# Second layer of an eight-core AdaLN kernel: projections with the normalisation in the weights, two-part queries and keys, attention by query group

**Profile.** How to read it: one execution, slowest core, us unless ns; L and a number is a source line. 1 busy time by engine, 2 the same in 40 slices (tenths; PEclk the granted TensorE clock), 3 DMA queues, 4 the chain that set the end, 5 groups by cost and what they waited for, 6 DMA issues and landing times.

```text
span 314.0 us, 4833 instructions; the slowest of 8 cores (307.8 to 314.0 us)
## 1 busy us (share of the span) xinstructions
PE 235.8 (75%) x1656; PEld 153.8 (49%) x1656; DVE 205.3 (65%) x641; ACT 152.7 (49%) x280; POOL 88.6 (28%) x103
## 2 busy tenths in 40 slices
PE   1357679999594269861766779877769999989983
PEld 0135555644232042750755742323357888767761
DVE  1899966566714730049974766869576677787873
ACT  3257247254232420203476788988634555645450
POOL 5358152642501013012221005857730000400000
PEclk9999979999779558995555757999987999999996
DMA  6999800005107970034000002546300440000000
GB/s 152 300 341 342 287 4 2 2 0 204 65 1 225 280 298 2 2 80 140 1 0 0 3 0 54 145 107 189 116 0 0 116 153 3 1 0 2 0 0 33
DMA packets 9287, 28.66 MB, mean 91 GB/s; under 512 B 1128, under 2 KB 3624, under 8 KB 8240
## 3 DMA queue, kind: packets, MB, share of 16 engines
q1 hardware_dynamic: 9264, 28.36, 28.7%
HBM read 28.08 MB, written 0.28 MB: 90 GB/s over the span
## 4 chain that ended last, share of the span: by engine, by line
DVE 38%; PE 37%; ACT 10%; issue 6%; DMA 4%; POOL 3%; SPq 0%; DVEq 0%; ACTq 0%
PE pair L1842 6%; DVE STATS L925 6%; PE pair L1544 4%; PE pair L1853 4%; DVE PROB L1373 4%; PE pair L1553 3%; PE pair L1656 3%; DVE PROB L1270 3%; ACT HPART L885 3%; DVE MV L934 3%; DVE HPART L1367 2%; PE pair L1674 2%; PE pair L1775 2%; DMA X<-in_x 2%; POOL RSTD L569 2%
## 5 line engine op out<-in xcount | busy, mean ns | idle before, releaser
L1842 PE MATMUL pair<-FTPART,WPART 128*128 128x512 f32 x192 | 50.8, 404 | 0.4 <-DVE RL L1324 0.4
L651 POOL TENSOR_TENSOR WPART<-WG,WPART 128x512 fp32r<-128x512 f32 x24 | 31.1, 1321 | 69.1 <-ACT WPART L896 36.5
L569 POOL TENSOR_TENSOR RSTD<-VAR,HALF 128x4 f32<-128x4 f32 x25 | 26.4, 1057 | 73.9 <-DVE VAR L939 73.9
L1842 PEld LDWEIGHTS pair<-FTPART,WPART 128*128 128x128 f32 x192 | 37.5, 196 | 8.7 <-issue 0.4
L885 ACT ACTIVATE HPART<-PROB 128x512 fp32r<-128x512 f32 x32 | 20.3, 634 | 32.8 <-DVE PROB L1373 32.8
L860 ACT ACTIVATE PROB<-pair 128x1024 f32<-128x1024 f32 x34 | 32.4, 1028 | 6.0 <-PE pair L1775 4.3
L1367 DVE TENSOR_TENSOR HPART<-PROB,HPART 128x512 fp32r<-128x512 f32 x32 | 23.3, 729 | 16.3 <-ACT HPART L885 15.4
L1853 PE MATMUL pair<-HPART,WPART 128*128 128x512 f32 x96 | 28.7, 408 | 3.7 <-DVE HPART L1367 3.6
L1270 DVE TENSOR_TENSOR PROB<-PROB,MASK 128x128 f32<-128x128 f32 (+1 forms) x34 | 22.1, 674 | 6.2 <-ACT PROB L860 6.2
L1775 PE MATMUL pair<-PROB,VQ 128*32 128x512 f32 (+15 forms) x256 | 19.7, 421 | 6.9 <-DVE PROB L1270 6.7
L1373 DVE TENSOR_TENSOR PROB<-pair,PROB 128x512 f32<-128x512 f32 x32 | 21.9, 684 | 2.6 <-PE pair L1842 2.6
(11 more groups left out here) (245 smaller groups left out, 447.0 us busy)
## 6 DMA issues: line engine op xcount, KB each, us to landing
W<-in_w SPq DMA_DIRECT2D x4, 2048.0 KB, 22.4
LATE<-in_w SPq DMA_DIRECT2D x4, 2048.0 KB, 12.2
WG<-in_wg SPq DMA_DIRECT2D x8, 256.0 KB, 3.0
WG<-in_wu SPq DMA_DIRECT2D x8, 256.0 KB, 3.4
WG<-in_wd SPq DMA_DIRECT2D x8, 256.0 KB, 4.3
VQ<-shares SPq DMA_DIRECT2D x8, 256.0 KB, 3.5
X<-in_x SPq DMA_DIRECT2D x4, 256.0 KB, 8.4
WMOD<-in_wmod SPq DMA_DIRECT2D x2, 384.0 KB, 17.6
```

What stands on the lines that cost most here:

```text
L569: rstd = pool.tensor_tensor(RSTD[:, g, :], VAR[:, g, :], HALF[:, :], ALU.pow)
L651: i = pool.tensor_tensor(WPART[1][:, m % RING, k, :], WG[:, m % 2, k, :], WPART[0][:, m % RING, k, :], ALU.subtract)
L1842: i = pe.matmul(bank, WPART[w][:, m % RING, k, P * c:P * (c + 1)], FTPART[f][:, :], start=(step == 0), stop=(step == 2))
```

**Starting point.**

| what | value |
|---|---|
| median of 3 runs | 323.1 us (316.31 to 323.9) |
| the profiled execution's own time | 315.73 us |
| its span, core 2, the slowest | 314.0 us |
| spans of the eight cores | 307.8 to 314.0 us |
| busy: PE, DVE, ACT, POOL | 235.8, 205.3, 152.7, 88.6 us |
| second layer's normalisation and projections | 137.5 to 185.5 us of the span |
| attention units | 185.5 to 224.4 us |
| own tiles between attention and experts | 224.5 to 235.2 us |
| experts | 235.2 us to the end |

**Task.**

```python
def _L1_attn_ref(x, ln_w, ln_b, w_qkv, w_out):
    mu = jnp.mean(x, axis=-1, keepdims=True)
    var = jnp.mean(jnp.square(x - mu), axis=-1, keepdims=True)
    xn = (x - mu) * jax.lax.rsqrt(var + LN_EPS) * ln_w + ln_b
    q, k, v = map(to_heads, jnp.split(xn @ w_qkv, 3, axis=-1))   # 8 heads of 8
    q = _l2norm(q)                      # t * rsqrt(sum(t * t) + 1e-12)
    k = _l2norm(k)
    sim = jnp.einsum('bhid,bhjd->bhij', q, k) * 8.0
    sim = jnp.where(causal_mask, sim, jnp.finfo(sim.dtype).min)
    attn = jax.nn.softmax(sim, axis=-1)
    o = jnp.einsum('bhij,bhjd->bhid', attn, v)
    return o.transpose(0, 2, 1, 3).reshape(b, n, -1) @ w_out

# second layer; x comes from the first one
h = _layernorm(x, axis=-1) * (1 + ca) + sa
x = x + ga * _L1_attn_ref(h, ...)
h = _layernorm(x, axis=-1) * (1 + cb) + sb
x = x + gb * _L1_ffn_ref(h, ...)        # router, top 2 of 8, silu(x @ wg) * (x @ wu) @ wd
```

**Change tried.** Weights: the second normalisation's centring is multiplied into the projection weights (WK), so the projection gives centred columns next to the products for values and keys; ScalarE takes the variance from squares of those 128 columns, and VectorE scales values, keys and own queries with it out of PSUM and adds a constant row C4. The second statistics pass and the ScalarE pass that made ZA go. The own queries' tokens are picked by four matmuls with SELECT in each group. Queries and keys are split in two parts in 32-bit format (3 products of 8 in 32 rows for a head), turned as 32-bit blocks, and scores are fp32r matmuls. An attention unit is now one key tile (or two on the diagonal), all eight heads and 128 own queries: 36 units, of which 12 have a mask. The own tile of a query group is turned, joined, normalised and turned again between later units; only the last one comes after attention. Order lists for each engine are new.

```diff
+SUMS_TURNED = (5, 16, 26)
+OUTPUT_TURNED = (7, 18, 28)
+JOINED = (9, 20, 30)
+INPUTS_TURNED = (15, 25, 34)
+ROUTED = (18, 29)
+SUMMED = (4, 12, 24)
+OUTPUT_NORMED = (13, 24, 33)
+INPUTS = (16, 27, 35)
...
+def width(u, kt):
+    return P - DIAG * max(kt - GT * UNITS[u][0], 0)
+def blocks(u):
+    _, tiles = UNITS[u]
+    return [(kt, width(u, kt), sum(QH * width(u, k) for k in tiles[:n])) for n, kt in enumerate(tiles)]
...
+            rest_of_weights(0)
+            rest_of_weights(1)
+            own_rsqrt(0)
+            rest_of_weights(2)
+            own_rsqrt(1)
+            rest_of_weights(3)
+            second_part_of_input(0)
+            rest_of_weights(4)
+            own_rsqrt(2)
+            second_part_of_input(1)
+            rest_of_weights(5)
+            rest_of_weights(6)
+            second_part_of_input(2)
+            own_rsqrt(3)
+            second_part_of_input(3)
...
+            act.wait_ge(s_wqkv, 16)
+            act.activation(LNWQKV, WQKV, ACT.Copy, scale=COLS[:, LNW:LNW + 1])
+            act.activation(LNBS, COLS[:, LNB:LNB + 1].to_broadcast([P, P]), ACT.Copy).then_inc(s_fold, 1)
+            act.wait_ge(s_folds, 1)
+            act.activation(WK[:, 0:INNER], BANK[5][:, 0:INNER], ACT.Copy)
+            act.activation(WK[:, INNER + P:], BANK[5][:, INNER:3 * INNER], ACT.Copy)
+            act.activation(C4, BANK[5][:, 3 * INNER:6 * INNER], ACT.Copy).then_inc(s_fold, 1)
...
+            def modulated(g):
                 act.wait_ge(s_ztr1, g + 1)
+                act.activation(HT1[:, GW * g:GW * (g + 1)], BANK[2 + g % 2], ACT.Identity, bias=MODC[:, 4:5], scale=MODC[:, 3:4])
+                act.activation(HTO[:, own(g)], BANK[5][:, 0:P], ACT.Identity, bias=MODC[:, 4:5], scale=MODC[:, 3:4])\
+                    .then_inc(s_ft, 1)
+            def deviations(g):
                 act.wait_ge(s_qkv, g + 1)
+                if g == 0:
+                    act.wait_ge(s_const, 3 + E1 + 2)
+                for t in range(GT):
+                    act.activation(CENTRED[:, t, :], BANK[t // 2][:, 2 * P * (t % 2):2 * P * (t % 2) + P], ACT.Square,
+                                   accum_out=VAR2[:, g, t:t + 1])
+                act.activation(CENTRED[:, GT, :], BANK[4][:, INNER:P + INNER], ACT.Square, accum_out=VAR2[:, g, GT:])\
+                    .then_inc(s_var2, 1)
+                act.wait_ge(s_var2, 2 * g + 1)
+                act.activation(RSTD2[:, g, :], VAR2[:, g, :], ACT.Sqrt, bias=EPSL[:, :], scale=1.0 / P).then_inc(s_var2, 1)
...
+            def squares(g):
+                act.wait_ge(s_kq, 2 * g + 2)
+                act.activation(NKQ[:, g, 0:GT].rearrange("p t (h d) -> p (t h) d", d=DH), keys(g), ACT.Square)
+                act.activation(NKQ[:, g, GT], QO[:, g, :], ACT.Square).then_inc(s_square, 1)
...
             def root(g):
                 act.wait_ge(s_sum, g + 1)
                 act.activation(INV[:, g], SUMS[:, g], ACT.Sqrt, bias=EPS[:, :]).then_inc(s_root, 1)
...
+            def first_parts(g):
+                act.wait_ge(s_nkq, 2 * g + 2)
+                if g == 0:
+                    act.wait_ge(s_const, 3 + E1 + 5)
+                to = KS[:, g].rearrange("p t h (k d) -> p (t h) k d", d=DH)[:, :, 0:TERMS:2, :]
+                of = NKQ[:, g, 0:GT].rearrange("p t (h d) -> p (t h) d", d=DH).unsqueeze(2)
+                act.activation(to, of.to_broadcast(list(to.shape)), ACT.Copy)
+                for s in range(SIDES):
+                    to = query_side(g, s, slice(0, 2))
+                    of = NKQ[:, g, GT].rearrange("p (a s d) -> p s a d", s=SIDES, d=DH)[:, s].unsqueeze(2)
+                    i = act.activation(to, of.to_broadcast(list(to.shape)), ACT.Copy)
+                i.then_inc(s_hi, 1)
+            def keys_turned(g):
+                act.wait_ge(s_kt, g + 1)
+                act.activation(KPAIR[:, :, GW * g:GW * (g + 1)], PAIRS[3][:, :, :], ACT.Copy).then_inc(s_ktc, 1)
+            def first_part_of_input(t):
+                act.wait_ge(s_etr, t + 1)
+                act.activation(FTPART[0][:, own(t)], e_turned(t), ACT.Identity, bias=MODC[:, 1:2], scale=MODC[:, 0:1])\
+                    .then_inc(s_ft, 1)
+            act.wait_ge(s_modc, 4)
+            modulated(0)
...
+            modulated(0)
+            modulated(1)
+            deviations(0)
+            modulated(2)
+            squares(0)
+            deviations(1)
+            root(0)
+            modulated(3)
+            first_parts(0)
+            squares(1)
+            deviations(2)
+            root(1)
+            keys_turned(0)
+            first_parts(1)
+            squares(2)
+            deviations(3)
+            root(2)
+            keys_turned(1)
+            first_parts(2)
+            squares(3)
+            root(3)
             act.preload_act_table(ACT.Exp)
...
                 if u >= 4:
                     act.wait_ge(s_pv, u - 3)
                 act.wait_ge(s_s, u + 1)
...
+            def second_norm1(g):
+                normalise("d1", g, x_at(g), lambda t: ZA[:, GT * g + t, :])
+            def keys_and_values(g):
+                dve.wait_ge(s_var2, 2 * g + 2)
+                dve.reciprocal(RSTD2[:, g, :], RSTD2[:, g, :]).then_inc(s_kq, 1)
+                dve.wait_ge(s_kq, 2 * g + 1)
+                for t in range(GT):
+                    kv = BANK[t // 2][:, 2 * P * (t % 2) + P:2 * P * (t % 2 + 1)]
+                    dve.scalar_tensor_tensor(out=values(GT * g + t), in0=kv.rearrange("p (h d) -> p h d", d=DH),
+                                             scalar=RSTD2[:, g, t:t + 1],
+                                             in1=C4[:, INNER:].rearrange("p (h d) -> p h d", d=DH),
+                                             op0=ALU.mult, op1=ALU.add)
+                dve.scalar_tensor_tensor(out=QO[:, g, :], in0=BANK[4][:, 0:INNER], scalar=RSTD2[:, g, GT:], in1=C4[:, 0:INNER],
+                                         op0=ALU.mult, op1=ALU.add).then_inc(s_kq, 1)
...
+            def unit_length(g):
                 dve.wait_ge(s_root, g + 1)
...
+                dve.reciprocal(INV[:, g], INV[:, g]).then_inc(s_nkq, 1)
+                dve.wait_ge(s_nkq, 2 * g + 1)
+                inv = INV[:, g, 0:GT].rearrange("p t h -> p (t h)").unsqueeze(2)
+                dve.tensor_tensor(NKQ[:, g, 0:GT].rearrange("p t (h d) -> p (t h) d", d=DH), keys(g),
+                                  inv.to_broadcast([P, GT * HEADS, DH]), ALU.mult)
+                dve.tensor_tensor(NKQ[:, g, GT].rearrange("p (h d) -> p h d", d=DH), QO[:, g, :].rearrange("p (h d) -> p h d", d=DH),
+                                  INV[:, g, GT].unsqueeze(2).to_broadcast([P, HEADS, DH]), ALU.mult).then_inc(s_nkq, 1)
...
+            def second_parts(g):
+                dve.wait_ge(s_hi, g + 1)
+                ks = KS[:, g].rearrange("p t h (k d) -> p (t h) k d", d=DH)
+                dve.tensor_tensor(ks[:, :, 1, :], NKQ[:, g, 0:GT].rearrange("p t (h d) -> p (t h) d", d=DH), ks[:, :, 0, :], ALU.subtract)
+                nq = NKQ[:, g, GT].rearrange("p (a s d) -> p s a d", s=SIDES, d=DH)
+                dve.tensor_tensor(query_slots(g, slice(2, 3))[:, :, :, 0, :], nq, query_slots(g, slice(0, 1))[:, :, :, 0, :],
+                                  ALU.subtract).then_inc(s_lo, 1)
+            def queries_turned(g):
+                dve.wait_ge(s_qtr, g + 1)
+                dve.tensor_copy(QPAIR[:, g].rearrange("p s q n -> p (s q n)"), BANK[5]).then_inc(s_qtc, 1)
...
+            second_norm1(1)
+            spread_added(3)
+            second_norm1(2)
+            keys_and_values(0)
+            second_norm1(3)
+            squares_summed(0)
+            keys_and_values(1)
+            unit_length(0)
+            squares_summed(1)
+            second_parts(0)
+            keys_and_values(2)
+            unit_length(1)
+            queries_turned(0)
+            squares_summed(2)
+            second_parts(1)
+            keys_and_values(3)
+            unit_length(2)
+            queries_turned(1)
+            squares_summed(3)
+            second_parts(2)
+            unit_length(3)
+            queries_turned(2)
+            second_parts(3)
+            queries_turned(3)
...
             def masked(u):
                 dve.wait_ge(s_p, u + 1)
...
+                for kt, w, at in blocks(u):
+                    first = PROB[:, u % 4, :, at:at + QH * w].rearrange("p b (x i) -> p b x i", i=w)[:, :, :, 0:DIAG]
+                    mask = MASK[:, :].unsqueeze(1).unsqueeze(1).to_broadcast(list(first.shape))
+                    i = dve.tensor_tensor(first, first, mask, ALU.mult)
+                i.then_inc(s_pm, 1)
...
+            def summed(g):
+                dve.wait_ge(s_pv, ENDS[g])
+                dve.tensor_copy(OTS[:, :, own(g)], sums(g).rearrange("p (q n) -> p q n", q=QUADS)).then_inc(s_ots, 1)
...
+            def output_stats(g):
+                dve.wait_ge(s_y, g + 1)
+                dve.bn_stats(STATS[:, 0, g, :], joined_output(g)).then_inc(LNS["e"]["stats"], 1)
```

(191 more changed lines are left out.)

472 lines of the change are left out of this document (145 added, 327 removed).

**Outcome.** New time over old: 1.094, so slower.

The changed kernel takes 347.9 us, the median of 5 runs (345.8 to 355.3); beside it the kernel before took 318.3 us. The ratio is 1.094, with a 95% interval of 1.088 to 1.101: the change makes the kernel 9% slower. The profiled execution has a span of 346.1 us on core 2, also the slowest core before.

A forecast was written before the change was run, and what follows sets the result against it. The prediction took a loop through the engines' queues before attention to bound the change: 316 us, plus 20 for that stretch, minus 2.5 for the tail, attention and experts unchanged, gives about 333 us, range 316 to 348 us.

The forecast's parts named there:

- The loop: Second layer's first stretch: projection of group g+1 waits behind turned keys of g-1; first exponential 15 to 29 us later.
- A round: One pass from projection through turned keys to the next projection in the first stretch, priced at 14 to 16 us.
- Scaling and unit length: Within a round: reciprocal and five scalings out of PSUM 2.1 us, unit length 1.1 us.
- squares and root: Within a round: five squares and a root on ScalarE, 2.5 us.
- 20 us more for this stretch: Norms, projections and turned keys before attention: 20 us added to the total.
- Attention, the step that failed: Attention units: 32 full and four half exponentials instead of 34 full ones, so about the same length.
- The clock: TensorE in the first stretch: clock was 0.55 and should stay low, as it has gaps.
- The tail: Between attention and experts: one own tile remains instead of four, routing product leaves the path; 10.7 us become about 8.
- The sum: Whole kernel: 316 + 20 - 2.5 = about 333 us; slower by over 2% given 0.70.

**Why the prediction was right in direction and wrong in size.**

- **Main cause.** The kernel became 29.7 us slower for two causes of like size. The stretch of norms, projections and turned keys grew from 48.0 to 62.8 us, because TensorE's queue holds each later projection behind turned keys that depend, through the queues of ScalarE and VectorE, on the projection before. Attention grew from 38.9 to 55.5 us: 8.7 us are the calls that finish the core's own tiles between its units, and the other 8 us are units that TensorE bounds when its clock is low (0.77 on average, 0.92 before). With both gone, the calls put behind attention and one core at clock 1.00, attention took 38.6 us.
- **The loop, right.** The prediction followed a loop of projection, squares, scaling, unit length, parts, turned keys, next projection, and put the first exponential 15 to 29 us later; it came 17.9 us later (203.4 against 185.5 us), 14.8 of them within the stretch. Moving two projections ahead of the turned keys, with nothing else changed, brought the stretch from 62.8 to 53.1 us and the kernel from 347.9 to 337.0 us.
- **A round, a little too long.** I priced a round of this loop at 14 to 16 us; the chain of waits shows 11.9 us. Scaling and unit length together took 2.5 us (177.67 to 180.12) instead of 2.1 and 1.1, and squares and root 1.7 us (175.91 to 177.65) instead of 2.5. My estimate of 20 us more for this stretch was 5 us too high.
- **Attention, the step that failed.** I counted ScalarE's exponentials, 32 full and four half ones against 34, and held the attention stage to its old length. That takes ScalarE as the bound also after the change. ScalarE's busy time indeed stayed (35.9 us against 33.7), but it now waited 16.8 us for scores. A unit costs TensorE 1.00 us at full and 1.73 us at half clock, against 1.03 us for its exponential, and 0.77 was the clock granted on average, 0.92 before. TensorE has 845 instructions there instead of 386, as a value matmul now takes at most 128 columns and before took up to 512; its weight loads grew from 11.2 to 34.7 us. I had no price for TensorE's unit in the sum at all, and none for the own tiles' calls, which I moved in between the units at no cost.
- **What the 16.6 us are made of.** With the own tiles finished behind the last unit attention took 46.8 us at the same clock of 0.77, so 8.7 us are the calls between units: their matmuls and the in-order queues of VectorE and TensorE that stand still for them. The other 8 us go with the clock of TensorE. In one execution of that kernel the eight cores took between 46.8 us at 0.77 and 38.6 us at 1.00, where ScalarE was busy for 34.6 and TensorE for 35.4 us; the kernel before took 38.9 us. The low clock is thus what puts TensorE on top. It does not carry the calls: with them in place one core at a clock of 0.93 still took 50.4 us. 32-bit score operands are part of TensorE's price: with bf16 ones attention was 1.5 to 3.9 us shorter, though the whole kernel was not. That handovers alone bind it is not borne out: in both clocks the score and value pieces of a unit follow each other without a gap, outside the waits at the calls.
- **The clock, not settled.** The prediction said that it would stay low in the first stretch since TensorE has gaps there (it was 0.68, before 0.60), and asked nothing about attention. With the gaps filled by idle matmuls the slowest core showed no higher clock there (0.66) and little more in attention (0.75 and 54.7 us), but six other cores had 0.73 to 0.75 there and 0.87 to 0.93 in attention, which took 50.4 to 53.0 us. The kernel took 348.8 us all the same. With half of the value products left out the clock fell to 0.50 to 0.53 on all cores. What sets it was not found; the kernel before had 1.00 on all cores in attention from about 10 us on.
- **The tail, right.** I gave the one own tile left between attention and experts 8 us instead of 10.7 and named GpSimd's queue; it took 7.9 us. GpSimd came to the last root 1.3 us after its input was there (263.34 to 264.66), behind the seventh expert's weights.
- **The sum.** I added 20 us for the first stretch and took off 2.5 for the tail. The term of attention, 0 instead of 16.6, is the miss; 5 us too many in the first stretch hid a part of it, by luck. The total of 333 us also started from 316 us, the fast end of the times before.

TensorE's busy time has to be read with care here. The Trainium skill, page "Trainium Kernel Development and Optimization", section "Performance Expectations", calls matmul busy time a bad metric for the distance to the roofline, as matmuls are pipelined. The traces agree that it misleads, here by the clock: with half of the value products left out, TensorE's busy time in attention rose from 50.3 to 54.3 us, as the clock was 0.50 instead of 0.77. The length of a unit from start to start, at a known clock, is what told the bound.

**What to carry to other kernels.**

Write down one round of every loop that runs through several engines' queues, in the order of their programs; less work on the busiest engine gains nothing if the round gets longer, and the order of two calls was worth 9.7 us here. When units of work are reshaped, price a unit anew on each engine and at both TensorE clocks, not only on the engine that was the bound. Finishing early parts between units is not free: its calls stand in the same queues as the units (8.7 us here), and pay only if they shorten the tail by more, as they did (25.7 to 7.9 us). And read a stage on all cores: the same work took 38.6 us on one core and 46.8 us on another, and that spread showed what the clock costs.

**What the runs showed of the hardware that I had not expected.**

Less work for TensorE was no faster: with 320 of 640 value instructions gone its clock was 0.50 in attention (0.50 to 0.53 on all cores) instead of 0.77 on average, and the stage took 58.5 us instead of 55.5.

Several stretches of attention had a mean granted clock of exactly 0.81, between the two levels, and there sixteen value instructions took 0.74 us, between 0.64 and 1.08: in the kernel with the filled gaps

```profile
216.00 0.74 PE L1894 MATMUL pair<-PROB,VQ 128*32 128x128 f32 x16
```

The Trainium skill, page "TensorE: Matmul & The Clock Gate", Part 1, names a third state of 13/16 of the clock, set by a peak-current limit. The traces agree on the state, as 13/16 is 0.81; no run here shows its cause. It is not what made the first units slow, which ran at 0.50.

A square of 128x128 with a sum along the row takes ScalarE two instructions that overlap (0.28 and 0.19 us, the next square 0.26 us after the first); four of them took 1.14 us in the chain, not the four times 0.48 us that a scaled 128x128 pass would suggest.
